# One-column Newton roots with pointer scalars, and a normalisation applied on ScalarE

**Trace summary.** The page is one execution under the profiler, slowest core; times in us unless marked ns, Lnnn a source line. Parts: engine busy times, 40 slices in busy tenths (PEclk is TensorE's granted clock), DMA queues, the critical chain, the costliest instruction groups (busy, mean ns, idle before and its releaser), DMA issues.

```text
span 219.2 us, 3671 instructions; the slowest of 8 cores (216.2 to 219.2 us)
## 1 busy us (share of the span) xinstructions
PE 184.2 (84%) x1344; PEld 121.6 (55%) x1344; DVE 165.6 (76%) x357; ACT 125.1 (57%) x226; POOL 55.6 (25%) x78
## 2 busy tenths in 40 slices
PE   8379797159999999999859988875999948979992
PEld 8376443026554444577557554743798936845451
DVE  2549779992858449999999988999666954899045
ACT  2266935343869993987856847191679467640000
POOL 0065167830000052775578740000000000000000
PEclk9958999857999999999996999997599996999999
DMA  6999814000145187993071119402300000000005
GB/s 157 263 273 255 268 25 167 0 0 3 16 175 190 25 207 186 185 289 121 13 249 37 44 44 288 147 2 46 152 1 0 3 6 3 0 3 3 3 5 189
DMA packets 8583, 22.18 MB, mean 101 GB/s; under 512 B 1008, under 2 KB 4592, under 8 KB 7280
## 3 DMA queue, kind: packets, MB, share of 16 engines
q1 hardware_dynamic: 8560, 21.85, 34.6%
HBM read 17.65 MB, written 1.05 MB: 85 GB/s over the span
## 4 chain that ended last, share of the span: by engine, by line
DVE 34%; PE 22%; ACT 17%; issue 11%; POOL 8%; DMA 4%; SPq 1%; POOLq 0%; DVEq 0%; ACTq 0%
PE sc_ps L525 6%; PE main L525 5%; DMA gate_region<-setup_consts 4%; PE main L671 4%; DVE kvq_up L1003 4%; DVE xb L956 3%; PE main L425 3%; PE sc_ps L671 3%; POOL att_h L1266 3%; POOL att_h L1280 2%; POOL rms L1266 2%; DVE kd_region L1225 2%; ACT stacks L705 2%; ACT gate_region L705 2%; DVE att_h L1069 2%
## 5 line engine op out<-in xcount | busy, mean ns | idle before, releaser
L425 PE MATMUL main<-kvq_up,pre_v 128*128 128x512 f16 x96 | 23.8, 409 | 0.9 <-DVE stacks L1049 0.6
L434 PE MATMUL main<-xto_region,kvq_up 128*128 128x512 f16 x96 | 21.2, 379 | 0.0
L525 PE MATMUL main<-pre_v,gate_region 128*128 128x256 f16 x88 | 14.5, 292 | 3.4 <-issue 2.6
L425 PEld LDWEIGHTS main<-kvq_up,pre_v 128*128 128x128 f16 x96 | 9.7, 104 | 13.7 <-issue 2.7
L525 PE MATMUL main<-pre_v,kvq_up 128*128 128x256 f16 x88 | 15.0, 297 | 1.4 <-issue 1.4
L705 ACT ACTIVATE kvq_up<-raw 128x512 bf16<-128x512 f32 (+2 forms) x12 | 10.8, 902 | 7.9 <-DMA raw<-w_k 7.9
L434 PEld LDWEIGHTS main<-xto_region,kvq_up 128*128 128x128 f16 x96 | 9.3, 98 | 10.6
L1280 POOL TENSOR_TENSOR tmp<-kd_region,tmp 128x512 f16<-128x512 f32 x7 | 12.4, 1777 | 10.8 <-ACT tmp L688 10.8
L688 ACT ACTIVATE att_h<-kd_region 128x256 f16<-128x256 f32 x22 | 9.0, 410 | 10.1 <-DVE kd_region L1225 9.7
L525 PE MATMUL sc_ps<-pre_v,gate_region 128*128 128x256 f16 x88 | 14.6, 293 | 0.0
L1003 DVE SCALAR_TENSOR_TENSOR kvq_up<-raw,w_scale,kvq_up 128x2048 f16<-128x2048 f32 (+1 forms) x6 | 12.7, 2109 | 2.2 <-ACT kvq_up L688 2.1
(11 more groups left out here) (201 smaller groups left out, 457.9 us busy)
## 6 DMA issues: line engine op xcount, KB each, us to landing
raw<-w_gate SPq DMA_DIRECT2D x2, 1024.0 KB, 5.9
raw<-w_up SPq DMA_DIRECT2D x2, 1024.0 KB, 6.7
stacks<-tmp SPq DMA_DIRECT2D x12, 128.0 KB, 2.4
stacks<-gate_region SPq DMA_DIRECT2D x12, 128.0 KB, 2.4
xa<-x_pre SPq DMA_DIRECT2D x2, 512.0 KB, 6.9
raw<-w_k SPq DMA_DIRECT2D x2, 512.0 KB, 7.8
raw<-w_v SPq DMA_DIRECT2D x1, 1024.0 KB, 12.9
xb<-x_own SPq DMA_DIRECT2D x1, 1024.0 KB, 14.4
```

The lines of the kernel that those rows point to most:

```text
L425: last = nc.tensor.matmul(ps[:], a[s][:, c, tile(t)], weight(m, w, c), start=(n == 0 and c == 0 and w == 0), stop=(n == len(passes) - 1 an ...
L434: last = nc.tensor.matmul(ps[:], weight(m, s, c)[:, g * P:(g + 1) * P], a[w][:, c, :], start=(c == 0 and n == 0), stop=(c == DC - 1 and n ...
L525: last = nc.tensor.matmul(ps[:, i * HALF:(i + 1) * HALF], weight(m, w, c)[:, cc * P:(cc + 1) * P], x2t[part][:, cc, tok], start=(part == 0 ...
```

**Timings so far.**

| what | value |
|---|---|
| median of 3 runs | 221.31 us (220.7 to 221.5) |
| the profiled execution's own time | 221.12 us |
| its span, slowest core | 219.2 us (cores 216.2 to 219.2) |
| PE busy | 184.2 us (84%) |
| DVE busy | 165.6 us (76%) |
| ACT busy | 125.1 us (57%) |
| POOL busy | 55.6 us (25%) |
| the chain that ended last | DVE 34%, PE 22%, ACT 17%, issue 11%, POOL 8% |

**Computes.**

```python
def _layernorm(x, axis=-1, eps=1e-05):
    m = jnp.mean(x, axis=axis, keepdims=True)
    v = jnp.var(x, axis=axis, keepdims=True)
    return (x - m) / jnp.sqrt(v + eps)
...
        # attention; o comes from a scan over blocks of 64 tokens with a decayed state per head
        o = o * jax.lax.rsqrt(jnp.mean(o * o, axis=-1, keepdims=True) + EPS)
        o = u * o
        return o @ W_out.T
...
        g = jnp.einsum('th,ih->ti', xf, gate_w) * gate_s
        u = jnp.einsum('th,ih->ti', xf, up_w) * up_s
        hdn = jax.nn.silu(g) * u
        out = jnp.einsum('ti,hi->th', hdn, down_w) * down_s
...
    x = x + _L0_attn_ref(_layernorm(x, axis=-1), ...)
    x = x + _L0_ffn_ref(_layernorm(x, axis=-1), ...)
```

**Patch.** The gates' root now makes -v/2 once and then needs two operations per Newton iteration instead of three (DVE) or four (POOL): one-column operands serve as pointer scalars of `tensor_scalar`. x2's norm becomes one such one-column chain per tile, two chains interleaved, and a further operation makes the shift -mean x root. The apply of x2's norm moves from DVE to ACT, as an `Identity` activation with scale and bias per token; a semaphore norm2_ready connects the two.

```diff
--- before.py
+++ after.py
@@ -214,7 +214,7 @@
         ones = sb("ones", [P])
         setup = gate_region[:, 2 * PIECE:2 * PIECE + N_SETUP]
         k_decay, chunk_decay = sb("k_decay", [NT, H]), sb("chunk_decay", [HG])
-        stats, mv, ln_y = sb("stats", [NT, 6]), sb("mv", [NT, 2]), sb("ln_y", [3, NT])
+        stats, mv, ln_y, ln2 = sb("stats", [NT, 6]), sb("mv", [NT, 2]), sb("ln_y", [3, NT]), sb("ln2", [5, NT])
         ss = sb("ss", [len(GROUPS), FC])
         norm = sb("norm", [3, FC + 1])
         pw = sb("pw", [len(GROUPS), 10])
@@ -260,6 +260,7 @@
         chain, pool_chain = sem("chain"), sem("pool_chain")
         xn_ready, xn2_ready, x_hi, x2_hi, g_hi = sem("xn_ready"), sem("xn2_ready"), sem("x_hi"), sem("x2_hi"), sem("g_hi")
         kd_done, kd_hi, kd_lo, v_hi = sem("kd_done"), sem("kd_hi"), sem("kd_lo"), sem("v_hi")
+        norm2_ready = sem("norm2_ready")
         k_hi, k_lo, q_hi, q_lo = sem("k_hi"), sem("k_lo"), sem("q_hi"), sem("q_lo")
         p_hi, p_lo, p_used = sem("p_hi"), [sem("p_lo0"), sem("p_lo1")], sem("p_used")
         k_decay_ready, q_dec_done, inter_done, state_decayed, state_ready = sem("k_decay_ready"), sem("q_dec_done"), sem("inter_done"), sem("state_decayed"), sem("state_ready")
@@ -755,6 +756,12 @@
                     act.wait_ge(p_used if half == 0 else pe["o"], c)
                 copy(probs[0][:, 2 * half:2 * half + 2].rearrange("p a g m -> p (a g m)"), p32[half]).then_inc(p_hi, 1)
 
+            def second_normed(t):
+
+                act.wait_ge(norm2_ready, t + 1)
+                nc.scalar.activation(xn2[:, t, :], x2[:, t, :], ACT.Identity, bias=ln2[:, 4, t:t + 1],
+                                     scale=ln2[:, 2, t:t + 1]).then_inc(xn2_ready, 1)
+
             def u_out(c):
                 act.wait_ge(pe["u"], c + 1)
                 copy(u_sb[:, c, :], bank_of["u", c][:]).then_inc(freed["u"], 1)
@@ -878,6 +885,9 @@
                     square("gu1", ["up1"])
 
             act.wait_ge(pe["o"], NT)
+            act.wait_ge(inter_done, NT)
+            second_normed(0)
+            second_normed(1)
             x_high("x2", x2t, 0, x2_hi, X_UP, bank_of["x2", 0])
             x_high("x2", x2t, 1, x2_hi, X_UP, bank_of["x2", 1])
 
@@ -898,6 +908,9 @@
                     x_high("gt", gt, 3, g_hi, 1.0, bank_of["gt", 3])
                 if k >= 1:
                     hidden_high(k - 1)
+                if k == RES_AT:
+                    second_normed(2)
+                    second_normed(3)
                 if k == X2_AT:
                     x_high("x2", x2t, 2, x2_hi, X_UP, bank_of["x2", 2])
                     x_high("x2", x2t, 3, x2_hi, X_UP, bank_of["x2", 3])
@@ -940,6 +953,22 @@
                     yield from linked(tt(t, y, y, ALU.mult))
                     yield from linked(stt(t, t, -0.5, vv, ALU.mult, ALU.mult))
                     yield from linked(stt(y, t, 1.5, y, ALU.add, ALU.mult))
+
+            def rsqrt_column(y, t, vv, half):
+
+                yield from linked(ts(half, vv, -0.5, None, ALU.mult))
+                yield from linked(ts(y.bitcast(I32), vv.bitcast(I32), -0.5, RSQRT_SEED, ALU.mult, ALU.add))
+                for _ in range(3):
+                    yield from linked(ts(t, y, y, half, ALU.mult, ALU.mult))
+                    yield from linked(ts(y, t, 1.5, y, ALU.add, ALU.mult))
+
+            def second_norm(t):
+
+                yield from linked(nc.vector.bn_aggr(mv[:, t, :], stats[:, t, :]))
+                vv, t_, y, half, shift = (ln2[:, r, t:t + 1] for r in range(5))
+                yield from linked(ts(vv, mv[:, t, 1:2], LN_EPS, None, ALU.add))
+                yield from rsqrt_column(y, t_, vv, half)
+                ts(shift, mv[:, t, 0:1], y, -1.0, ALU.mult, ALU.mult).then_inc(norm2_ready, 1)
 
             def layer_norm(src, dst, t0, n, done, measured=False):
                 if not measured:
@@ -1082,9 +1111,9 @@
             def gates(c):
 
                 dve.wait_ge(freed["o"], c + 1)
-                vv, t, y, r = (rms[:, k, c:c + 1] for k in range(4))
+                vv, t, y, r, half = (rms[:, k, c:c + 1] for k in range(5))
                 yield from linked(ts(vv, ss_o[:, c:c + 1], SIGMA2, RMS_EPS, ALU.mult, ALU.add))
-                yield from rsqrt(y, t, vv)
+                yield from rsqrt_column(y, t, vv, half)
                 ts(r, y, SIGMA_R, None, ALU.mult).then_inc(r_ready, 1)
 
             def gated(c):
@@ -1199,7 +1228,7 @@
             residual(1)
 
             dve.wait_ge(inter_done, NT)
-            in_turn(layer_norm(x2, xn2, 0, 2, xn2_ready, True))
+            in_turn(second_norm(0), second_norm(1))
             read_look(0)
             x_low("gt", gt, 2, g_hi, 2, 1.0, bank_of["gt", 2])
             x_low("x2", x2t, 0, x2_hi, 0, X_UP, bank_of["x2", 0])
@@ -1233,7 +1262,7 @@
                     x_low("gt", gt, 3, g_hi, 3, 1.0, bank_of["gt", 3])
                 if k == RES_AT:
                     residual(3)
-                    in_turn(layer_norm(x2, xn2, 2, 2, xn2_ready, True))
+                    in_turn(second_norm(2), second_norm(3))
                 if k == X2_AT:
                     x_low("x2", x2t, 2, x2_hi, 2, X_UP, bank_of["x2", 2])
                     x_low("x2", x2t, 3, x2_hi, 3, X_UP, bank_of["x2", 3])
@@ -1334,14 +1363,13 @@
 
                 pool.wait_ge(freed["o"], c + 1)
                 ts = nc.gpsimd.tensor_scalar
-                vv, t, y, r = (rms[:, k, c:c + 1] for k in range(4))
+                vv, t, y, r, half = (rms[:, k, c:c + 1] for k in range(5))
                 link(ts(vv, ss_o[:, c:c + 1], SIGMA2, RMS_EPS, ALU.mult, ALU.add))
+                link(ts(half, vv, -0.5, 1.0, ALU.mult, ALU.mult))
                 link(ts(y.bitcast(I32), vv.bitcast(I32), -0.5, RSQRT_SEED, ALU.mult, ALU.add))
                 for _ in range(3):
-                    link(mul(t, y, y))
-                    link(mul(t, t, vv))
-                    link(ts(t, t, -0.5, 1.5, ALU.mult, ALU.add))
-                    link(mul(y, y, t))
+                    link(ts(t, y, y, half, ALU.mult, ALU.mult))
+                    link(ts(y, t, 1.5, y, ALU.add, ALU.mult))
                 ts(r, y, SIGMA_R, 1.0, ALU.mult, ALU.mult).then_inc(r_ready, 1)
 
             for c in range(NT):
```

**Effect.** Slower: a run takes 2.0% more time than it did.

The changed kernel takes 225.37 us (median of 4 runs, 224.7 to 226.37) against 221.0 us for the kernel before: ratio 1.0196, 95% interval 1.0138 to 1.0253. It is 4.4 us slower. The prediction was 220.8 us, with a range that ended at 222.3.

A forecast was written before the change was run, and what follows sets the result against it. No engine alone was taken to bound the kernel, but short dependent chains across POOL, ACT, PE and DVE. Gates gain 0.9 us, tiles 2 and 3 lose about 0.5, leaving 0.4 to 0.5: 220.8 us, range 219.2 to 222.3.

The forecast's parts named there:

- The gates save about 1 us ahead of x2's norm: Gates 1 and 2 on POOL: 1.6 us off POOL, 0.9 us gained for tile 2's out projection and first x2 transposes.
- The gain survives tiles 0 and 1: x2's first norm and apply: ACT's 1.59 us of idle time there lets the 0.9 us gain survive.
- the norm's extra 0.4 us: x2's norm: one-column pairs with pointers, plus operations for -v/2 and the shift, take about 0.4 us more.
- the step on the idle time: x2's tiles 0 and 1: ACT has 1.59 us idle, so taking over the apply leaves the 0.9 us gain.
- The apply's price: Apply of x2's norm: DVE sheds 1.00 us, ACT pays about 0.6 us a tile.
- Tiles 2 and 3: Second norm: ACT waits for DVE, spends 1.2 us before the silu; x2 parts PE awaits slip about 0.5 us.
- ScalarE stays the chain until 169 us, and 0.4 to 0.5 us of gain is left: After the second norm: ACT remains the chain until 169 us; 0.4 to 0.5 us of gain remains at the end.
- The other side: Dear pointer operations leave POOL no gain, ACT's 1.2 us reaches the end: 222.3 us; slower by over 0.5%: chance 0.22.
- Its first half: In the gates: the pointer operations are dear enough that POOL gains nothing.

**Why the prediction was wrong.**

**The main cause.** The kernel became slower because ScalarE, which runs its instructions in order, now waits at feed-forward step 3 for VectorE's norm of x2's tiles 2 and 3 and then applies it, ahead of the silu of step 4. Its copies of the same two tiles, which TensorE needs for the first step of the second half, come 9.1 us after that norm starts instead of 6.1 (median of the cores), and TensorE stands still for 2.5 to 3.5 us on seven of eight cores (0.6 us on the eighth). With only those two applies back on VectorE, and ScalarE's wait for the norm gone with them, the kernel took 220.58 us (ratio to before 1.0002, 0.9957 to 1.0047) against 225.37 us (ratio 1.0196), all else of the change kept.

**The gates save about 1 us ahead of x2's norm: right in size, by two errors that cancel.** The prediction took 1.6 us off GpSimd (POOL) and let TensorE's u projection hold back all but 0.9 us of it. With only the gates changed every core reached x2's first norm about 1.0 us sooner, and the kernel took 219.89 us (ratio 0.9965, 0.9921 to 1.0009). GpSimd itself gained no more than that. One gate on GpSimd went from 4.28 us (117.08 to 121.36) to 3.72 us (113.70 to 117.42 with the gates alone), and two in a row up to the step behind them from 9.61 to 8.84 us: ten operations of some 0.2 us and their gaps are gone, but the six left in each gate's iterations take 0.34 and 0.26 us instead of 0.19. What it gained went through to the norm. VectorE had stood idle 0.86 us for the root ahead of the gated o of tile 2, and after the change not at all. The u projection did keep back TensorE's next transposes, as forecast (on core 7 they start at 128.86 us, right behind it, for an operand that was ready at 128.37), but x2's norm of tiles 0 and 1 does not stand behind those.

**The gain survives tiles 0 and 1: wrong.** The prediction said that ScalarE has idle time at x2's tiles 0 and 1, so that taking over the apply costs nothing there and only the norm's extra 0.4 us is paid. The one-column norm, with its shift, did cost 0.5 us more (2.95 against 2.45 us on core 7). But the step on the idle time failed, because an idle engine shortens nothing in a chain: the apply stands between the norm and the transposes wherever it runs, and it took 1.52 us for two tiles on ScalarE against 1.00 on VectorE. From the start of x2's first norm until x2's low parts are done the changed kernel takes 6.5 us against 5.7, and 5.9 with the applies on VectorE. Another 0.2 us went in the last gate, which VectorE runs interleaved with the weight scales (2.92 against 2.70 us from its first operation to the gated o, on core 7). When the second norm began, the whole microsecond had been given back.

**The apply's price was mis-sized.** The prediction took 0.6 us a tile, as ScalarE's copies take; one took 0.81 us, and two in a row 1.52 us. The Trainium skill (ScalarE: Activation LUTs, section "What ACT_TABLE_LOAD costs") gives an activation with immediate scale and bias 186 ns plus 0.833 ns an element, and 93 ns for each per-partition operand. For 512 elements and two such operands that is an estimate of 799 ns; the trace shows 800 to 817 ns, so it agrees.

**Tiles 2 and 3: the mechanism was seen, its size was not, and this is the step that failed.** The prediction said that ScalarE must wait for the norm, that the x2 copies would slip and TensorE wait for them, and took 0.5 us for it; the copies slipped by 3.0 us. It priced 1.2 us of work and put the wait at nothing, and let slack behind it take up part. The price was read from core 7, the slowest, where the silu of step 4 began at 155.58 us, 2.4 us after the norm's first operation, since that core had run the steps ahead at the lower clock (granted clock 0.66 from 150 to 160 us). Even there the changed kernel's ScalarE waited about 0.5 us past that time, its two applies held the silu back a further 1.4 us, and the copies came 1.3 us later. On the other cores the silu came 0.7 to 1.8 us after the norm's first operation, and the norm takes 2.9 us, so the wait costs 1.1 to 2.2 us there, and nothing of wait or work was taken up before the copies (on core 2 the silu slipped by 3.57 us and the copies by 3.55). With the wait alone, and the applies on VectorE, the copies came 1.7 us later than before by the medians (7.8 against 6.1) and 2.3 us later than in the same kernel without the wait, and the kernel took 222.37 us. With the applies moved behind the squares of step 4, so work and no wait, it took 221.88 us. Wait and work delay TensorE's step almost additively (2.3 and 1.4 us alone, 3.6 together on core 2).

**"ScalarE stays the chain until 169 us, and 0.4 to 0.5 us of gain is left": wrong.** TensorE was what the delay reached. Before, on core 2, it ran on from 151 to 174 us with no gap above 0.3 us, so there was nothing to take the delay up. On core 2 the stop of 3.47 us was followed by a stretch at 1.2 GHz (granted clock 0.83 over 160 to 170 us, where the kernel before had 1.00), in which four matmuls take 1.06 us instead of 0.60. The delay grew from 3.6 us at the first step behind the copies to 5.1 us at TensorE's next stop, counted from the norm's start (29.3 against 24.2 us). After that stop both kernels have a further stretch at 1.2 GHz, which was shorter in the changed one (three groups of four matmuls at 1.06 us or nearly so, six before), and at the end the delay was 3.8 us. By the medians of the cores the kernel takes 66.3 us from the second norm to the end, against 62.6. Core 4 stopped for only 0.64 us, kept the full clock behind the stop (1.00 over 160 to 170 us) and took 64.2 us, where the other seven took 66.2 to 66.8; as it had also come through the steps ahead at the lower clock, this does not isolate the clock's share.

**The other side.** The prediction's way to a slower kernel named both the dear pointer operations and ScalarE's work beside the silus, and gave it 222.3 us. Its first half did not happen, since GpSimd gained 0.8 us over two gates in a row; the second was the right one, but without ScalarE's wait, and at less than a third of the size: 1.3 us over the kernel before, where 4.4 were measured.

**What to carry to other kernels.**

Before work with a wait is moved onto an in-order engine, look up when its producer finishes against when the next instruction in that queue could start, and do so on several cores: the slowest core of a page may be the one whose clock hid the wait. Here the same two activations cost 4.8 us ahead of a ready silu and 1.3 us some instructions later, and idle time on the receiving engine is worth nothing where the moved work is itself a link of the chain. Fewer operations in a Newton chain need not mean a shorter chain, since per-partition scalar operands make each one longer: on GpSimd a gate went from 4.28 to 3.72 us, on VectorE the norm of two tiles went from 2.45 to 2.95 us, its shift included.

**What the runs showed of the hardware.**

- Per-partition scalar operands of one-column operations are not free. On DVE one such operand took an operation from 0.15 to 0.21 us and two took it to 0.27; on POOL from 0.19 to 0.26 and 0.34 (L1368, L1372 and L1371 of the changed kernel). Timeline groups of the changed kernel's norm, duration min/median/max in ns:

```profile
L962 DVE TENSOR_SCALAR ln<-ln x12: 264/266/273, 130.6 to 155.4; 128x1 f32<-128x1 f32 x12
L963 DVE TENSOR_SCALAR ln<-ln x12: 203/208/212, 130.9 to 155.7; 128x1 f32<-128x1 f32 x12
L969 DVE TENSOR_SCALAR ln<-mv x4: 148/151/154, 130.0 to 153.5; 128x1 f32<-128x1 f32 x4
...
L762 ACT ACTIVATE xb<-xa,ln x4: 800/809/817, 132.7 to 156.8; 128x512 f32<-128x512 f32 x4
```

- Whether the clock falls after a stop of TensorE of about 2 us differed from core to core in one execution, that of the kernel with ScalarE's wait alone. After stops of 1.98 to 2.25 us four cores had a granted clock of 0.83 from 158 to 168 us; after stops of 1.77 to 2.24 us the other four kept 1.00. From the second norm to the end the first four took 65.0 to 65.7 us, three of the others 63.0 to 63.9 and the last 65.2. The Trainium skill (TensorE: Matmul & The Clock Gate, section "What's actually happening") says that the clock is set by how busy the array has been recently; the order of stop and fall on the four cores agrees with it, and the other four show that the length of this one stop does not decide it.
- A POOL operation on one column that mostly takes 0.34 us took 1.93 us from 121.47 on core 7 of the changed kernel, while DVE ran an operation on two tiles in SBUF from 121.46. The Trainium skill (GPSIMD Engine Reference, section 1, Specifications) says that GpSimd shares its SBUF interfaces with VectorE, with contention from VectorE operations on two SBUF inputs; the coincidence agrees, but no run here isolated it.
